# A gated state-space and sparse feed-forward block on one core: D*u on TensorE, free places for the sums of y, x loaded first, weight splits on GpSimd

**Trace summary.** One profiled execution on the slowest core, in us unless ns is written; L12 is line 12 of the kernel. 1 busy time (PEld: TensorE's weight loads), 2 busy tenths in 40 slices (PEclk: granted clock), 3 DMA queues, 4 the chain that ended last, 5 costly groups with the idle time before them and its releaser, 6 DMA issues. The chain is left out here.

```text
span 220.1 us, 3279 instructions
## 1 busy us (share of the span) xinstructions
PE 179.1 (81%) x1086; PEld 126.8 (58%) x1086; DVE 178.5 (81%) x295; ACT 131.3 (60%) x248; POOL 128.3 (58%) x120
## 2 busy tenths in 40 slices
PE   8369645796574499996899999579999998999891
PEld 7235332453231269673567885535769865899681
DVE  0578999999999999799998997997989979333921
ACT  3575299958536928989956589757446970113300
POOL 2503466599978949989885994999544631100000
PEclk9856978599766599999999999955999999999998
DMA  5219994984089000300069610000001000010001
GB/s 142 87 57 242 299 404 156 211 171 97 6 182 203 0 0 22 78 0 0 2 147 214 151 23 0 0 1 0 4 0 48 3 0 0 0 51 0 1 0 51
DMA packets 7969, 16.80 MB, mean 76 GB/s; under 512 B 1160, under 2 KB 5776, under 8 KB 7184
## 3 DMA queue, kind: packets, MB, share of 16 engines
q1 hardware_dynamic: 7808, 16.57, 29.5%
q10 hardware_dynamic: 144, 0.02, 0.1%
HBM read 13.84 MB, written 1.18 MB: 68 GB/s over the span
## 5 line engine op out<-in xcount | busy, mean ns | idle before, releaser
L426 POOL TENSOR_TENSOR prod<-state,bc_all 128x512 f32<-128x512 f32 x64 | 82.7, 1306 | 28.8 <-DVE state L706 27.3
L706 DVE TENSOR_TENSOR_SCAN state<-decay,drive 128x512 f32<-128x512 f32 x64 | 77.5, 1214 | 0.2
L475 ACT ACTIVATE decay<-delta_d,a_neg 128x255 f32<-128x255 f32 x96 | 40.8, 467 | 10.9 <-DVE state L706 9.9
L812 PE MATMUL y_ps<-prod,gather 128*64 128x256 f32 x256 | 41.3, 430 | 6.7 <-POOL prod L426 6.6
L630 DVE TENSOR_TENSOR drive<-du_ps,bc_all 128x512 f32<-128x512 f32 x64 | 42.6, 678 | 1.2 <-PE du_ps L878 0.9
L917 PE MATMUL work<-xnt_lo,up_hi 128*128 128x256 f32 x120 | 35.5, 296 | 0.0
L917 PE MATMUL work<-xnt_hi,up_lo 128*128 128x256 f32 x120 | 33.9, 283 | 0.0
L917 PE MATMUL work<-xnt_hi,up_hi 128*128 128x256 f32 x120 | 33.9, 282 | 0.0
L812 PEld LDWEIGHTS y_ps<-prod,gather 128*64 128x64 f32 x256 | 16.6, 148 | 22.1 <-POOL prod L426 11.0
L917 PEld LDWEIGHTS work<-xnt_lo,up_hi 128*128 128x128 f32 x120 | 22.9, 191 | 5.0 <-issue 4.6
L917 PEld LDWEIGHTS work<-xnt_hi,up_lo 128*128 128x128 f32 x120 | 22.9, 191 | 0.0
(11 more groups left out here) (111 smaller groups left out, 260.0 us busy)
## 6 DMA issues: line engine op xcount, KB each, us to landing
bc_all<-bc_rows_dram SPq DMA_DIRECT2D x6, 1024.0 KB, 9.6
delta_d<-sp_abs SPq DMA_DIRECT2D x12, 128.0 KB, 2.4
x_sb<-in_x_dram SPq DMA_DIRECT2D x4, 256.0 KB, 12.4
bc_all<-bc_rows_dram SPq DMA_DIRECT2D x2, 512.0 KB, 10.0
up_raw<-in_w_gate_dram SPq DMA_DIRECT2D x1, 1024.0 KB, 12.5
up_raw<-in_w_up_dram SPq DMA_DIRECT2D x1, 1024.0 KB, 14.5
down_sb<-in_w_down_dram SPq DMA_DIRECT2D x1, 1024.0 KB, 16.8
bc_all<-bc_rows_dram SPq DMA_DIRECT2D x2, 384.0 KB, 6.9
```

Of the source, the lines that this page charges most:

```text
L426: pool.tensor_tensor(prod[:, n % N_PROD], state[:, n % N_STATE], bc_all[:, b % 2, 1, step[2] % NH][:, None].broadcast_to([P, 2, L]), ALU.m ...
L475: last = act.activation(decay[n % N_DECAY][:, r, 1:L], steps[:, 1:L], ACT.Exp, scale=a_neg[:, 2 * c + r, np:np + 1])
L706: dve.tensor_tensor_scan(state[:, n % N_STATE].rearrange("p a t -> p (a t)"), decay[n % N_DECAY][:].rearrange("p a t -> p (a t)"), drive[: ...
L812: last = pe.matmul(y_ps[HALF * r:HALF * r + HALF, c], gather[:], prod[:, n % N_PROD, r], start=(np == 0), stop=(np == NH - 1), tile_positi ...
```

**Timings so far.**

| what | value |
|---|---|
| time, median of 3 runs | 220.86 us (220.49 to 224.36) |
| profiled execution, its own time | 221.87 us |
| its span in the profile | 220.1 us |
| TensorE busy, matmuls | 179.1 us (81%) |
| VectorE busy | 178.5 us (81%) |
| ScalarE busy | 131.3 us (60%) |
| GpSimd busy | 128.3 us (58%) |
| mean granted TensorE clock | 0.887 |

**Reference program.**

```
z = layernorm(x); xs = in_proj_w @ ctx                      # per batch, 256 channels x 256 positions
u = silu(causal_conv4(xs) + conv_b)
dt_lo, Bm, Cm = split(x_proj_w @ u)                         # 8, 16 and 16 rows
delta = softplus(dt_proj_w @ dt_lo + dt_proj_b)
state_t = state_(t-1) * exp(delta_t * A) + delta_t * u_t * B_t    # 16 states per channel
y_t = sum_n(state_t[n] * C_t[n])
y = (y + D * u) * silu(z)
x2 = x + tanh(g_xattn) * y
h = silu(layernorm(x2) @ w_gate) * (layernorm(x2) @ w_up)
out = x2 + tanh(g_ffn) * (keep_2_largest_of_4(h) @ w_down)
```

**Change tried.**

- Sums of y: no longer at a fixed lag. `sums k` takes units 2k and 2k + 1 together, at places of its own in the table of TensorE.
- D*u: TensorE adds it to y_ps by a matmul with the diagonal matrix tanh(g)*D before the sums of each half batch. The C rows of the projection weight are scaled by tanh(g) once, so y carries the gain. VectorE then multiplies y by silu(z) in one operation, and GpSimd's multiplication and the separate gain at the residual go.
- Residual of batch 0: TensorE adds x too, ScalarE copies the result; for the other batches VectorE adds x.
- x of all four batches is loaded at the start (batches 0 and 1 from ScalarE's queue); bn_stats and bn_aggr of all batches stand in VectorE's list of the front, and their epsilon, rsqrt and shift are done once for all four.
- The low weight parts (up_lo), two of four of which VectorE made, are all made by GpSimd. Half of the softplus of batch 0 moves from VectorE to GpSimd, and its relu to ScalarE.
- The copies of the 8 projection rows (low) move from VectorE to ScalarE for batches 1 to 3. The selection of batches 0 and 1 takes two members in one operation of VectorE.
- Every place in the table is new.

```diff
-SUM_LAG = 3
+ADDED = (0,)
 PLACED: every place new; among them
-    ("split_up", 0): dict(A=9.9, G=15.9), ("split_up", 3): dict(A=20.9, V=23.85), ("split_up", 1): dict(A=10.6, V=11.5),
+    ("split_up", 0): dict(A=4.75, G=7.1), ("split_up", 3): dict(A=16.07, G=21.1), ("split_up", 1): dict(A=9.05, G=10.35),
-    ("finish", 3, 0): dict(V=61.75, G=66.8), ("finish", 3, 1): dict(V=67.01, G=74.05), ("flush",): dict(T=65.65),
+    ("finish", 3, 0): dict(V=60.8), ("finish", 3, 1): dict(V=71.4),
+    ("sums", 0): dict(T=6.7), ("sums", 1): dict(T=8.37), ("sums", 2): dict(T=10.1), ("sums", 3): dict(T=10.17),
...
-    placed = [(float(n), 0, ALL, ("unit", n // UNITS, n % UNITS)) for n in range(B * UNITS)]
+    steps = [((T, A), ("load",)), ((G, V), ("masks",)), ((T, A, V), ("conv", 0)), ((G,), ("taps",)),
+             ((A,), ("gate_in", 0)), ((V,), ("stats", 0)), ((V,), ("stats", 1)), ((T, A, V), ("x_dbl", 0)), ((S,), ("bc", 0)), ((T,), ("step", 0)),
+             ((V,), ("stats", 2)), ((V,), ("stats", 3)), ((A, V), ("softplus", 0, 0)), ((A,), ("tables",)),
+             ((T,), ("spread_delta", 0, 0)), ((T,), ("spread", 0, 0)), ((G, V), ("moments",)), ((S,), ("weights",)),
+             ((A, V), ("ahead",)), ((A, G), ("softplus", 0, 1)), ((A,), ("masks",))]
+    placed = [(float(n), 0, (A, V, G), ("unit", n // UNITS, n % UNITS)) for n in range(B * UNITS)]
# sync
-            sp.dma_start(x_sb[:, 0], x[0]...)          # batch 0 at the start, the others behind later steps
+            for later in range(2, B):
+                sp.dma_start(x_sb[:, later], x[later]...)
# gpsimd
-                    if step[1] % 2:
-                        continue
                     pool.tensor_tensor(up_lo[:, k, w], ..., ALU.subtract).then_inc(lo_ready, 1)
+                elif kind == "softplus" and b == 0:
+                    pool.wait_ge(du_ready, 1)
+                    ...                                  # sp_back, sp_lost, sp_abs, delta and du of half 1
-                elif kind == "finish":
-                    pool.tensor_tensor(mixed[:, step[2]], mixed[:, step[2]], z_gate[:, b % 2, step[2]],
-                                       ALU.mult).then_inc(mixed_ready, 1)
# scalar
+                    for first in range(2):
+                        act.dma_start(x_sb[:, first], x[first]...).then_inc(x_loaded[first], 16)
+                    act.wait_ge(skip_ready, 1)
+                    for c in range(C):
+                        act.activation(skip_diag[:, c], ident[:], ACT.Identity, scale=skip_g[:, c:c + 1]).then_inc(masks_cast, 1)
+                        act.activation(xproj_t[:, :, NS:2 * NS], xproj_t[:, :, NS:2 * NS], ACT.Identity,
+                                       scale=gains[:, 0:1]).then_inc(proj_scaled, 1)
+                        act.activation(skip_g[:], skip_sb[:], ACT.Identity, scale=gains[:, 0:1]).then_inc(skip_ready, 1)
+                        act.activation(sp_pos[:, c], bank[:, 0], ACT.Relu, bias=step_b_sb[:, c:c + 1]).then_inc(pos_ready, 1)
+                        act.activation(low[:, b % 2], bank[2 * NS:2 * NS + DR, 0], ACT.Copy).then_inc(low_ready, 1)
+                elif kind == "residual" and b in ADDED:
+                    act.activation(x2[:, b], bank[:], ACT.Copy).then_inc(x2_ready, C)
# vector
-                    dve.wait_ge(x_moments, C * (b + 1))
-                    dve.tensor_scalar(veps[:, b], moments[:, b, :, 1], EPS, None, ALU.add).then_inc(x_veps, 1)
+                elif kind == "moments":
+                    dve.wait_ge(x_moments, C * B)
+                    dve.tensor_scalar(veps[:], moments[:, :, :, 1], EPS, None, ALU.add).then_inc(x_veps, 1)
-                elif kind == "split_up" and step[1] % 2:
-                    dve.tensor_tensor(up_lo[:, k, w], ..., ALU.subtract).then_inc(lo_ready, 1)
-                    dve.scalar_tensor_tensor(mixed[:, c], u[:, b % 3, c], skip_sb[:, c:c + 1], y_ps[:, c], ALU.mult,
-                                             ALU.add).then_inc(skip_added, 1)
+                    dve.tensor_tensor(mixed[:, c], y_ps[:, c], z_gate[:, b % 2, c], ALU.mult).then_inc(mixed_ready, 1)
-                        last = dve.scalar_tensor_tensor(x2[:, b, c], bank[:, c], gains[:, 0:1], x_sb[:, b, c],
-                                                        ALU.mult, ALU.add)
+                    if b not in ADDED:
+                            dve.tensor_tensor(x2[:, b, c], bank[:, c], x_sb[:, b, c], ALU.add).then_inc(x2_ready, 1)
+                    if b < SIGNED:
+                        both = slice(2 * pair, 2 * pair + 2)
+                        dve.scalar_tensor_tensor(h_kept[:, c, both], bank[:], 0.0, h[:, c, both], ALU.is_ge,
+                                                 ALU.mult).then_inc(kept_ready, 2)
# tensor
+                if np == 0:
+                    pe.wait_ge(masks_cast, 4)
+                    pe.wait_ge(u_ready, b + 1)
+                    pe.wait_ge(*((mixed_ready, C * b + c) if n else (pos_ready, C)))
+                    for r in range(2):
+                        pe.matmul(y_ps[HALF * r:HALF * r + HALF, c], skip_diag[:, c, HALF * r:HALF * r + HALF], u[:, b % 3, c],
+                                  start=True, stop=False, tile_position=(0, HALF * r))
-                elif kind == "unit":
-                    n = index(*step[1:])
-                    if n >= SUM_LAG:
-                        sum_states(n - SUM_LAG)
+                elif kind == "sums":
+                    sum_states(2 * b)
+                    sum_states(2 * b + 1)
```

More of the change, by code:

```diff
@@ L53 @@
 PLACED = {
[L54 to L68, removed]
@@ L74 @@
[L74 to L78, removed]
@@ L84 @@
[L84 to L89, removed]
@@ new lines @@
+    ("x_dbl", 1): dict(T=3.15, A=4.3), ("bc", 1): dict(S=5.9), ("softplus", 1): dict(A=5.9, V=8.2, G=7.65),
+    ("delta", 1): dict(G=8), ("dup_delta", 1): dict(S=33), ("conv", 2, 0): dict(T=8.62), ("conv", 2, 1): dict(T=14.2),
+    ("conv", 2, 2): dict(T=14.37), ("conv", 2, 3): dict(T=18.4), ("gate_in", 2): dict(A=18.7),
+    ("x_dbl", 2): dict(T=20.72, A=21.95), ("bc", 2): dict(S=34.85), ("step", 2): dict(T=22.3),
+    ("softplus", 2): dict(A=23.6, V=25.1, G=23), ("delta", 2): dict(G=23.1), ("dup_delta", 2): dict(S=43.85),
@@ new lines @@
+    ("conv", 3, 0): dict(T=25.4), ("conv", 3, 1): dict(T=29.1), ("conv", 3, 2): dict(T=30), ("conv", 3, 3): dict(T=31.02),
+    ("gate_in", 3): dict(A=33.15), ("x_dbl", 3): dict(T=34.1, A=36.07), ("bc", 3): dict(S=52.45), ("step", 3): dict(T=37.55),
+    ("softplus", 3): dict(A=37.5, V=40, G=38.5), ("delta", 3): dict(G=40.8), ("dup_delta", 3): dict(S=55.8),
+    ("finish", 0, 0): dict(V=13.2), ("finish", 0, 1): dict(V=17.55), ("residual", 0): dict(T=17.17, V=20.7, G=19.5, A=16.95),
+    ("norm", 0): dict(V=21.95, A=20.4), ("normed", 0): dict(T=21.7, A=22.6, V=24), ("gate", 0, 1): dict(T=23.65, A=25.55),
@@ new lines @@
+    ("up", 0, 0): dict(T=25.52, V=29.85), ("gate", 0, 2): dict(T=24.25, A=26.05), ("gate", 0, 0): dict(T=22.82, A=23.8),
+    ("gate", 0, 3): dict(T=24.45, A=27.85), ("silu", 0): dict(A=27.95), ("up", 0, 1): dict(T=25.57, V=30.6),
+    ("up", 0, 3): dict(T=28.55, V=32.9), ("wins", 0, 0, 0): dict(T=33.9, V=35.15), ("up", 0, 2): dict(T=27.85, V=31),
+    ("wins", 0, 1, 1): dict(T=37.52, V=38.25), ("compare", 0, 0): dict(A=29.75, G=30.55),
+    ("wins", 0, 0, 1): dict(T=33.95, V=36.5), ("compare", 0, 1): dict(A=31.15, G=32.45), ("down", 0, 0, 0): dict(T=38.85),
@@ new lines @@
+    ("down", 0, 0, 1): dict(T=39.92), ("result", 0, None): dict(V=42.8, S=62.5), ("down", 0, 1, 0): dict(T=42.37),
+    ("wins", 0, 1, 0): dict(T=36.95, V=37.85), ("down", 0, 1, 1): dict(T=42.75), ("finish", 1, 0): dict(V=29.25),
+    ("norm", 1): dict(V=37.15, A=36.9), ("residual", 1): dict(T=34.6, V=36.5, G=34.45), ("finish", 1, 1): dict(V=35.5),
+    ("normed", 1): dict(T=38.9, A=38.75, V=41.6), ("gate", 1, 0): dict(T=43.1, A=42.25),
+    ("gate", 1, 1): dict(T=43.15, A=43.25), ("gate", 1, 2): dict(T=43.25, A=44.75), ("gate", 1, 3): dict(T=44.65, A=45.05),
@@ new lines @@
+    ("wins", 1, 1, 1): dict(T=53.5, V=54.25), ("finish", 2, 0): dict(V=46.7), ("finish", 2, 1): dict(V=50.65),
+    ("residual", 2): dict(T=49.85, V=51.1, G=51.95), ("norm", 2): dict(V=54.95, A=54.55),
+    ("normed", 2): dict(T=54.32, A=54.55, V=56.25), ("gate", 2, 0): dict(T=55.55, A=55.5),
+    ("gate", 2, 1): dict(T=57.15, A=58.65), ("gate", 2, 2): dict(T=59.45, A=59.8), ("gate", 2, 3): dict(T=59.75, A=62.6),
+    ("up", 2, 0): dict(T=61.47, V=63.25), ("up", 2, 1): dict(T=64.15, V=65.4), ("up", 2, 2): dict(T=64.7, V=66.55),
@@ new lines @@
+    ("silu", 2): dict(A=64.8), ("up", 2, 3): dict(T=64.72, V=68.4), ("compare", 2, 0): dict(A=76.55, V=69.51),
+    ("finish", 3, 0): dict(V=60.8), ("finish", 3, 1): dict(V=71.4), ("wins", 2, 0, 0): dict(T=68.52, V=70.55),
+    ("wins", 2, 0, 1): dict(T=68.9, V=71.35), ("compare", 2, 1): dict(A=79.5, V=69.85),
```

(98 more changed lines are left out.)

115 lines of the change are left out of this document (34 added, 81 removed).

**Forecast.** VectorE was taken to set the pace from first scan to last finish, followed by a tail that TensorE fills. Sum: 220.9 - 12.5 + 1 + 3 - 0.7 = 211.7 us; predicted 212 us, 8 times in 10 between 206 and 218 us.

**Effect.** The kernel now needs 3.6% less time.

| what | before | after |
|---|---|---|
| time, median of 4 runs | 220.68 us (219.90 to 224.36) | 212.79 us (211.21 to 214.29) |
| profiled execution, its own time | 221.87 us | 213.38 us |
| its span | 220.1 us | 211.6 us |
| first scan begins | 18.70 us | 20.45 us |
| last scan ends | 175.64 us | 168.50 us |

The ratio of the times is 0.964, with a 95% interval of 0.959 to 0.970. The forecast was 212 us.

The account below looks back on a forecast made before the run.

Parts of the forecast that it names:

- VectorE sets the pace between the scans: From first scan (18.7 us) to last finish (184 us) VectorE bounds the kernel, busy 37.65 of 40 us between 60 and 100 us.
- VectorE is relieved of 12.5 us: Between the scans, statistics of x, weight splits and smaller operations leave VectorE: 12 to 13 us, entered as 12.5 us.
- 3 us come back as waits: VectorE's waits on ScalarE, TensorE and DMA fill part of the freed time: 3 us.
- The waits as a fixed discount: The sum sets a flat 3 us of waits on ScalarE, TensorE and DMA against the 12.5 us of relief.
- TensorE takes the D*u matmuls into its gaps: Eight pairs of D*u matmuls and x of batch 0, an estimated 5 us, fit into gaps that TensorE has.
- The rival in the prediction: TensorE sets the pace, x loads delay the front 2 to 3 us, kernel ends at 221 us; within 2% had chance 0.17.
- The front gets 1 us longer as the statistics hold up the low copy: In the front, two batches' statistics ahead of the low copy may delay it and the first scan by about 1 us.
- The tail gives 0.7 us: The last finish loses GpSimd's multiplication of 0.73 us on the path, entered as 0.7 us; the tail otherwise keeps its work.

**Why the prediction was right, and where a step was not.**

**The cause.** The kernel became 3.6% faster (220.7 to 212.8 us) because two parts came together. VectorE, which is busy over 90% of the stage between the first and the last scan, was relieved there of 9.7 us (146.9 to 137.1 us busy), and the rest of the change kept that time from turning into waits: VectorE's idle time there stayed at 10.9 us (10.1 before). Neither is worth anything alone. With the statistics of x and the weight splits taken off VectorE but everything else as before, the kernel took 221.6 us; with everything else new but those two put back on VectorE it took 221.7 us; with both 212.8 us. Which pieces of the rest count (new places, D*u on TensorE, copies on ScalarE, half a softplus on GpSimd) was not taken apart, with one exception: with only the sums of y taken one at a time, 24 of the 64 earlier, the kernel took 215.8 to 222.1 us, so the order of the sums is among them.

**VectorE sets the pace between the scans: right with the new places, not with the old.** With the statistics alone put back there the changed kernel took 219.6 us and with the two splits alone put back 216.4 us: 6.8 and 3.6 us more, for 6.8 and 3.2 us of operations in the trace of before. But in the kernel before, 8.2 us less work of VectorE gained nothing. The prediction read the pace from one window of 40 us, from 60 to 100 us, in which TensorE is busy for 32.58 us. Cut in two it is 12.66 us of the first 20 and 19.92 us of the last 20: there TensorE had nothing free for a VectorE that comes sooner.

**VectorE is relieved of 12.5 us, and 3 us come back as waits: the sum held, both terms were too large.** It was 9.7 us, and waits grew by 0.8 us: net 8.9 us instead of 9.5. Part of the missing relief is in operations that became longer beside GpSimd's: three tensor_scalars of 128x512 took 3.1 us instead of 1.2 us, and three small shifts 1.3 us instead of 0.4 us. The front (1.75 us longer instead of 1 us) and the tail (1.4 us shorter instead of 0.7 us) missed by nearly the same and in opposite directions too. That the total came within 1 us of the forecast is in part luck.

**The waits as a fixed discount: the step that failed.** The prediction put 3 us for waits beside the relief and gave the new places no term. With the old places nearly the same relief (8.2 us less busy in the profiled execution) met 11.3 us more idle time. That execution took 225.5 us, 3.9 us above the median, so a usual one has an estimated 7 us more (11.3 less 3.9), and no profile of a usual one was taken. In that profile the waits grew in two stretches: by 5.3 us before 60 us, 2.6 us of it in a scan that began 0.15 us after a subtraction newly on GpSimd had ended, and by 5.2 us between 80 and 120 us, where VectorE waited for TensorE for 2.8, 1.3 and 2.6 us (1.3 us in the kernel before). That a usual execution has these waits too isn't shown. The forecast total is right since the rest of the change was there; nothing in the prediction said that it had to be.

**TensorE takes the D*u matmuls into its gaps: right as to the time.** With them left out the kernel took 214.1 us, no faster than with them. The page of the changed kernel puts 56% of its chain of waits on TensorE and that of before 22%, but the chain of before is followed back only to 123 us, so the two shares can't be compared. The rival in the prediction, that TensorE takes over and the time stays at 221 us, did not come about.

**TensorE's granted clock did not carry the gain, as far as the record goes.** The recorded mean went from 0.887 to 0.951, of which the front's part doesn't fit the lengths of its matmuls; in the stage of the scans it went from 0.88 to 0.93. But the times don't follow it. With x of two batches loaded later, one execution had a mean of 0.887, as the profiled one of the kernel before, and took 213.0 us; with the statistics and splits put back one had 0.931 and took 223.0 us; and the fastest of the changed kernel (211.2 us) had its lowest clock, 0.927.

**The front gets 1 us longer as the statistics hold up the low copy: size 1.75 us, cause another.** The early loads of x held up ctx of batch 0 by 0.9 us, which the prediction named only in its rival, at 2 to 3 us, and the projection's four matmuls took 1.90 instead of 1.03 us. With x of batches 0 and 1 loaded behind the others, the first convolution matmul was back at 3.72 us (4.63 with the change, 3.73 before), the four matmuls at 1.03 us, and the first scan came at 19.41 us instead of 20.45 us. Only then did the statistics hold up the copy, by 0.8 us: the mechanism of the prediction exists, hidden behind the loads.

**The tail gives 0.7 us: it gave 1.4 us, for a reason that stays open.** GpSimd's multiplication of 0.73 us is gone from the last finish. But with the statistics and splits alone moved, and this multiplication still there, the tail was 43.2 us (44.5 before, 43.1 with the change), and with the sums taken singly, and the multiplication gone, it was 44.8 us. So that the multiplication gave its 0.7 us isn't shown.

**What to carry to other kernels.**

Where one engine is busy over 90% of a stage and all engines run fixed lists, time taken from it may count only if the other lists fit the faster pace; measured in the old order such a change looked worthless here (221.6 us), and so did the rest of the change without it (221.7 us). Before relieving the busiest engine, look for stretches in which another one is full: a window of 40 us hid 20 us of them. To judge one half of a pair of changes, measure all four combinations. Before bulk data is loaded first, look at which small load starts the front and queue the bulk behind it (the first scan came 1.0 us sooner here).

**What the runs showed of the hardware.**

A tensor_scalar of VectorE (128x512, SBUF to SBUF) that takes 0.41 us took 2.30 us while GpSimd ran a subtraction from 38.75 to 41.09 us, and ended 0.28 us after it. The Trainium skill, "SBUF — State Buffer", section "Who interferes with whom", has VectorE, in its two-port modes, contend with GpSimd for a shared port pair that the first to issue holds for its whole instruction while the other blocks, and lists tensor_scalar among the operations that can enter such a mode. The trace agrees with that rule: GpSimd started 0.32 us earlier. It was not the moved work that did it: with the two splits that had moved put back on VectorE, the tensor_scalar still took 2.30 us (38.69 to 40.99 us), beside a subtraction of GpSimd from 38.37 to 40.71 us that was GpSimd's in the kernel before too, at a later place. So where a long operation of GpSimd is placed can cost VectorE time.

The four matmuls of the projection took 1.90 us in the changed kernel and 1.03 us in the kernel before, at a granted clock recorded as 1.00 in both cases. The longer time is that of the lower level: with the statistics put back among the scans they took 1.90 us too, and there 0.50 is recorded for the same matmuls. In the changed kernel the record of 1.00 over the whole front doesn't fit the lengths (eight matmuls of 128x256 took 1.97 us in it; in the kernel before such eight took 1.97 us at a recorded 0.50 and 1.08 us at a recorded 1.00). A granted clock on record is worth a check against the lengths of like matmuls. Why the lower level began ahead of the projection in the one kernel and behind it in the other was not settled.

Leaving the eight pairs of D*u matmuls out did not make TensorE less busy: 127.3 us against 124.1 us in the stage of the scans, at a granted clock of 0.89 instead of 0.93.
